# Statistics, softmax order and projection layout in a fused FFN, state-space scan and FFN kernel

## The chip, the cores and the metric

The kernel runs on one core of a Trainium2 chip. Its time is the device time of one launch in microseconds. The times given are the median of several runs, beside one more run under the profiler.

## What is computed

Input x is 2 x 2048 tokens of 2048 channels, float32. Three layers follow one another, each with a layernorm (LN) ahead of it and a residual sum behind it:

```
x = x + 0.5 * ffn(LN(x));  x = x + scan(LN(x));  x = x + 0.5 * ffn(LN(x))

def ffn(x):                       # a token is 4 streams of 512
    x_norm = x * rsqrt(mean(x * x) + eps)
    H_res = sinkhorn(x_norm @ W_res.T + base_res)      # 4 x 4 a token, 50 iterations, tau 0.1
    H_pre, H_post = softmax(x_norm @ W_pre.T + base), softmax(x_norm @ W_post.T + base)
    H_res = (1 - g) * I + g * H_res
    y = (sum over streams of x * H_pre) @ W_branch     # 512 x 512
    return H_res @ streams(x) + y * H_post

def scan(x):
    xp = x @ x_proj_w.T           # 2048 to 96: 64 for dt, 16 for B, 16 for C
    dt = softplus(xp[:64] @ dt_proj_w + b)
    h = exp(dt * A) * h + dt * B * x;  return h @ C + D * x      # state of 16 a channel
```

## The kernel before, in words

**Stages.** `build` runs four programs in a row: `ffn_program` (ffn1), `project_program`, `scan_program`, `ffn_program` (ffn2). A row is one stream of one token, 512 values; a group is 4 x 128 rows, 128 tokens. There are 32 groups. Each engine runs its instructions in the order in which the program gives them and waits on semaphores (`wait_ge`).

**An FFN program** works in two halves of GH = 16 groups (64 rows a partition, RH).

1. *Logits.* For each pair of groups c (16 pairs), PE transposes the rows (`transpose_rows`, L634), multiplies with the logit weights `wl` (`logit_parts`, L644) and adds four partial sums (`add_parts`, L654). ACT evicts each of these from PSUM: `transposed` (L809), `part_in` (L815), `logits_in` (L819), in the order of `logits_of_pair`. DVE meanwhile takes mean and variance of the rows of the first half by `bn_stats`; from them come a token's scale and shift (`token_variances`, `token_squares`, `token_rows`, with two powers on POOL). PE brings these to the tokens' layout (`values_to_tokens`).
2. *Weights of half 0* (`weights_of(0)` on DVE). A softmax of 8 logits and the log-domain start of Sinkhorn need six functions from ACT. DVE asks through the semaphore `ask` and waits for `given`; ACT serves all six in a row in `softmax_functions(0)`, behind pair 9 (FIRST_PAIRS = 10) and before pair 10. Then `absorb` runs five batches of 10, 10, 10, 10 and 9 iterations on DVE. Each ends with an exchange: DVE asks (L1048), ACT takes a logarithm (L842), DVE updates z (L1050, L1051), ACT takes the exponential (L844). ACT's order says where it serves one: `absorb_functions(0, 0)` behind pair 14, the other four behind the steps of `make_y(0)` that `FIRST_PLACES` names.
3. *make_y(0).* For each group n: PE mixes the streams by H_pre (`pre_mix`, L706), turns the result (`turn`, L714) and multiplies with W_branch (`branch`, L722). ACT evicts the three (L888 turned, L894 branch, L883 pre-mixed). The rows are loaded a second time into `ring`, whose space held the transposed rows until the last `logit_parts`. Between its evictions ACT gathers the statistics of half 1, PER_STEP = 6 row instructions a step: `sum_rows` for rows 16 to 63 (L853), `row_means`, and then `square_rows` for the same 48 (L867). The first 16 rows are done by DVE's `bn_stats` (`early_rows`, L1133).
4. *Half 0's coefficients.* When DVE is through and the squares are done, PE spreads the coefficients over the rows (`coefficients_to_rows`), which needs all evictions of `make_y(0)`.
5. *Weights of half 1, make_y(1) with the mixing of half 0, mixing of half 1.* The same with `softmax_functions(1)`.

**The projection** goes through the 32 groups in blocks of 8 and chunks of 4 (512 tokens). ACT normalises the rows (L208); PE transposes them (L1272, 16 a group); ACT evicts these (L1317) and at the end of a chunk stores 4 MB of `normed` (L1321). Behind each group's transposes PE does a quarter of the projection of the chunk before (`project_part`, L1259): the 96 columns of `wp` are stationary, 512 tokens stream. In the next chunk but one, at group 0, ACT evicts the 96 x 512 result (`projected_chunk`, L1297) and stores it (L1299).

Of the kernel before, what the change touches and what calls it, by code (L numbers as in the profile page):

```python
# [22 lines left out]
P = 128  # L23
# [3 lines left out]
W = D // STREAMS  # L27
# [3 lines left out]
Q = 4  # L31
# [13 lines left out]
NL = 24  # L45
NLP = 32
# [23 lines left out]
EARLY = 16  # L70
SUMMED = RH - EARLY
FIRST_PAIRS = 10
PER_STEP = 6
FIRST_PLACES = {1: 1, 6: 2, 10: 3, 14: 4}
# [183 lines left out]
def first_statistics(nc, e, m, s, rows):  # L258
    nc.vector.memset(m.bn[:, :, :], 0.0).then_inc(s["zeroed"], 1)
    e.wait_ge(s["zeroed"], 1)  # L260
    row_statistics(nc, e, m, s, rows, 0, 0)
# [13 lines left out]
def token_buffers(m, spare):  # L275
# [21 lines left out]
    m.bn_early = take(EARLY * 6).rearrange("p (r s) -> p r s", s=6)  # L297
    m.mvc_late = take(2 * RH).rearrange("p (k r) -> p k r", k=2)
    m.row_sum, m.neg_mean = take(SUMMED), take(SUMMED)
# [53 lines left out]
def ffn_program(nc, tag, s, src, dst, consts, w_logit, base, gate, w_branch, y_rows, spare, xh, following=None):  # L353
# [7 lines left out]
    with ExitStack() as ctx:  # L361
# [23 lines left out]
        lg = m.sb("lg", [P, HALVES * GH, NL])  # L385
# [36 lines left out]
        part_ps, lp = op[0][:, 0:2 * GT], op[1][:, 0:2 * NL]  # L422
        w_sum_ps = turned[:, 0:NLP]
        pre_ps = turned[:, 0:Q * GH * 4]
        off_ps = turned[:, Q * GH * 4:2 * Q * GH * 4]
# [188 lines left out]
        def _(pe):  # L614
# [33 lines left out]
            def add_parts(c):  # L648
# [24 lines left out]
            def pre_to_rows(half):  # L673
# [6 lines left out]
                mm.then_inc(s["pre_full"], 1)  # L680

# [85 lines left out]
            for c in range(pairs + 2):  # L767
# [17 lines left out]
            pe.wait_ge(s["squares"], SUMMED)  # L785
# [7 lines left out]
        def _(act):  # L793
# [37 lines left out]
            def softmax_functions(half):  # L831

                for i, (out, in_, f) in enumerate(
                        [(hp[:, :, :], hp[:, :, :], ACT.Exp)]
                        + [(tmp[:, :, :], z[:, :, :], ACT.Exp), (sm[:, :, :], sm[:, :, :], ACT.Ln)] * 2
                        + [(pr[:, :, :], z[:, :, :], ACT.Exp)]):
                    act.wait_ge(s["ask"], half * ASKS + i + 1)
                    A.activation(out, in_, f).then_inc(s["given"], 1)
# [7 lines left out]
            def sum_rows(begin, end):  # L846

                for r in range(begin, end):
                    if r % Q == 0:
                        act.wait_ge(s["loaded"][r // Q % 2], 16 + (GH + r // Q) // 2 * 16 + 16)  # L850
# [1023 lines left out]
```

## Time and profile before

| what | value |
|---|---|
| median of 3 runs | 3851.61 us (3849.74 to 3858.52) |
| profiled run | 3847.61 us |
| its span, first to last instruction | 3845.8 us |
| granted clock of PE, mean | 0.958 of full |
| busy: PE, DVE, ACT, POOL | 3517.7, 3356.8, 2678.5, 2671.3 us |
| bytes moved by DMA | 450.13 MB, 117 GB/s in the mean |

A row of a timeline gives start, duration, engine, line of the program, operation, the tile written and those read, shapes and count; merged rows are several instructions of a kind in a row. What stands in brackets is the idle time of the engine before it and what ended it. PE is matmul, PEld the load of its stationary operand, DVE VectorE, ACT ScalarE, POOL GpSimd, SP SyncE; a q behind a name is the engine's own queue, as in issuing a DMA. Durations of PE include the time until its last result has landed, so of a run of matmuls the distance from start to start is the pace.

### The profile page before, as it was taken

What the parts mean: (1) busy time and instruction counts of PE and PEld (TensorE: products, weight loads), DVE (VectorE), ACT (ScalarE), POOL (GpSimd) and SP (SyncE); (2) the same over time, 40 slices, a digit from 0 to 9 for tenths busy, and PEclk for the clock granted to TensorE, in tenths of its full rate; (3) what the DMA queues carried; (4) which work ended last, traced back from release to release, by engine and by line L of the source; (5) the groups of instructions that cost most, each with busy time, mean ns of one, the idle gap of its engine ahead of it and who ended that gap; (6) DMA issues with size and microseconds to landing.
All of it is one profiled execution on the core that took longest, in us unless ns stands there. A gap on an engine that the chain in (4) does not pass through costs nothing. (4 is left out here: it accounts for less than half of the span.)

```text
span 3845.8 us, 100478 instructions
## 1 busy us (share of the span) xinstructions
PE 3517.7 (91%) x33384; PEld 2544.3 (66%) x33384; DVE 3356.8 (87%) x5333; ACT 2678.5 (70%) x5398; POOL 2671.3 (69%) x2449
## 2 busy tenths in 40 slices
PE   7868768899999999999999999999999999888695
PEld 6423134478777878787777877787777777664231
DVE  7789453399999999999999999999999999887891
ACT  5665477577777777777777777777677777557554
POOL 0012100199999999999999999999999999800121
PEclk9989879899999999999999999999999999989898
DMA  8549798522122122112212211211221111195487
GB/s 310 198 144 314 263 352 305 148 70 59 43 63 66 37 56 65 51 36 67 65 37 54 74 44 31 81 54 40 60 65 43 37 40 42 41 313 200 144 309 260
DMA packets 397751, 450.13 MB, mean 117 GB/s; under 512 B 83341, under 2 KB 215053, under 8 KB 396941
## 3 DMA queue, kind: packets, MB, share of 16 engines
q1 hardware_dynamic: 292254, 338.48, 29.2%
q10 hardware_dynamic: 105008, 105.40, 8.2%
q8 instruction: 274, 4.49, 0.5%
q14 instruction: 215, 1.76, 0.1%
HBM read 291.24 MB, written 152.57 MB: 115 GB/s over the span
## 5 line engine op out<-in xcount | busy, mean ns | idle before, releaser
L1691 POOL TENSOR_TENSOR scan_ch<-scan_hs,scan_c_bc 128x512 f32<-128x512 f32 x2048 | 2532.0, 1282 | 185.3 <-DMA scan_c_bc<-projected 115.1
L1652 DVE TENSOR_TENSOR_SCAN scan_hs<-scan_decay,scan_h_last,scan_bx 128x512 f32<-128x512 f32 x2048 | 2439.2, 1259 | 26.3 <-PE scan_bx L1734 23.1
L1515 ACT ACTIVATE scan_decay<-scan_neg_dt,scan_a_pos 128x512 f32<-128x512 f32 x2048 | 1407.7, 712 | 0.3 <-DVE scan_hs L1652 0.2
L1734 PE MATMUL scan_bx<-scan_b_diag,scan_u_time 64*128 64x128 f32 x16384 | 1196.8, 286 | 20.4 <-DVE scan_hs L1652 14.9
L1760 PE MATMUL scan_acc<-spare_spare,scan_ch 128*128 128x128 f32 x8192 | 1192.5, 282 | 16.3 <-POOL scan_ch L1691 10.9
L1734 PEld LDWEIGHTS scan_bx<-scan_b_diag,scan_u_time 64*128 64x128 f32 x16384 | 1001.1, 188 | 285.1 <-DVE scan_hs L1652 162.5
L1760 PEld LDWEIGHTS scan_acc<-spare_spare,scan_ch 128*128 128x128 f32 x8192 | 885.0, 141 | 259.7 <-POOL scan_ch L1691 95.5
L573 POOL TENSOR_TENSOR ffn_pre_blk<-ffn_const,ffn_ms_pre 128x128 f32<-128x128 f32 x64 | 27.9, 439 | 400.4 <-PE ffn_xp L706 263.3
L1485 ACT ACTIVATE scan_ln1p<-scan_work 128x512 f32<-128x512 f32 x128 | 76.8, 600 | 312.6 <-PE scan_work L1711 312.6
L722 PE MATMUL ffn_yp<-ffn_wb,ffn_y_slots 128*128 128x512 f32 x512 | 249.9, 634 | 8.0 <-ACT ffn_y_slots L894 8.0
L580 POOL TENSOR_TENSOR ffn_mix_blk<-ffn_const,ffn_ms 128x32 f32<-128x32 f32 x256 | 56.6, 252 | 219.4 <-PE ffn_op L757 127.1
L1502 ACT ACTIVATE scan_u_time<-scan_turned_u 128x512 f32<-128x512 f32 x128 | 76.5, 597 | 148.7 <-PE scan_turned_u L1717 148.7
L722 PEld LDWEIGHTS ffn_yp<-ffn_wb,ffn_y_slots 128*128 128x128 f32 x512 | 99.0, 204 | 115.6 <-issue 102.8
L168 DVE BATCH_NORM_STATS2 carried_bn<-carried_rows x128 | 78.3, 680 | 92.7 <-DMA carried_rows<-x 90.1
L567 POOL TENSOR_TENSOR spare_spare<-spare_spare,ffn_const 128x16 f32<-128x16 f32 x4 | 11.6, 2897 | 203.8 <-DVE spare_spare L326 203.8
L1540 ACT ACTIVATE scan_b_diag<-spare_spare 128x64 f32<-128x64 f32 x448 | 152.8, 341 | 0.0
L1711 PE MATMUL scan_work<-spare_spare 65*128 65x512 f32 x256 | 132.5, 598 | 4.9 <-DVE spare_spare L1625 4.9
L1528 ACT ACTIVATE scan_h_last<-scan_hs,scan_keep_now 128x4 f32<-128x4 f32 x256 | 75.4, 295 | 83.7 <-DVE scan_hs L1652 79.4
L1753 PE MATMUL scan_acc<-scan_x_blk,spare_spare 128*128 128x512 f32 x256 | 131.0, 594 | 0.0
L925 ACT ACTIVATE spare_spare<-ffn_op,ffn_ms_off 128x512 f32<-128x512 f32 x160 | 96.7, 692 | 38.0 <-PE ffn_op L757 30.6
L1272 PE MATMUL project_tp<-project_const,carried_rows 128*128 128x128 f32 x512 | 74.2, 308 | 50.0 <-ACT project_xT L1317 33.0
L1259 PE MATMUL project_pp<-project_xT,project_wp 128*96 128x512 f32 x256 | 116.1, 599 | 0.0
(235 smaller groups left out, 3661.6 us busy)
## 6 DMA issues: line engine op xcount, KB each, us to landing
carried_rows<-x_dram SPq DMA_DIRECT2D x32, 1024.0 KB, 6.4
ffn_ring<-x_dram SPq DMA_DIRECT2D x32, 1024.0 KB, 5.8
carried_rows<-x SPq DMA_DIRECT2D x32, 1024.0 KB, 9.4
normed<-project_xT ACTq DMA_DIRECT2D x8, 4096.0 KB, 18.5
spare_spare<-normed SPq DMA_DIRECT2D x128, 256.0 KB, 2.7
scan_x_blk<-x SPq DMA_DIRECT2D x128, 256.0 KB, 2.7
x<-scan_o_sb ACTq DMA_DIRECT2D x128, 256.0 KB, 2.2
ffn_rows<-x SPq DMA_DIRECT2D x32, 1024.0 KB, 6.6
```

What stands on the lines that cost most here:

```text
L168: V.bn_stats(m.bn[:, bass.ds(r, 1), :], rows[:, bass.ds((b % 2) * R + r, 1), :]).then_inc(s["bn"], 1)
L722: mm = PE.matmul(yp[:, :], xpT[:, k * GT:(k + 1) * GT], wb[:, k, :], start=(k == 0), stop=(k == KB - 1))
L925: A.activation(out_rows(n)[:, r, :], banks_of(n)[r][:, :], ACT.Identity, bias=ms_off[:, r, n:n + 1]).then_inc(s["o_out"], 1)
L1259: mm = PE.matmul(pp[c % 2][:, :], wp[:, d, :], xT[:, d, c % 2, :], start=(d == 0), stop=(d == DT - 1))
L1515: A.activation(decay[:, n % RSLOTS, :], neg_dt[:, j % 2, :], ACT.Exp, scale=a_pos[:, j % DT, n:n + 1]).then_inc(s["decay"], 1)
L1540: A.activation(b_diag[:, par, p, a, :, e], lane_mask[:, :], ACT.Copy, scale=b_time[:, par, a, 2 * p + e:2 * p + e + 1]).then_inc(s["b_diag ...
L1652: V.tensor_tensor_scan(hs[:, n % HSLOTS, :], decay[:, n % RSLOTS, :], bx[n // 2 % 2][:, n % 2::2], h_last[:, j % DT, n:n + 1], ALU.mult, A ...
L1691: POOL.tensor_tensor(ch[:, n % GSLOTS, :], hs[:, n % HSLOTS, :], c_bc[:, par, n, :], ALU.mult).then_inc(s["scaled"], 1)
L1711: PE.matmul(z[:, :], wdt[:, j % DT, :], dt_in[:, par, :], start=True, stop=True).then_inc(s["z"], 1)
L1734: mm = PE.matmul(bx[p % 2][:, first:first + P], u_time[rows, j % 2, a, :], b_diag[rows, par, p, a, :, :].rearrange("p t e -> p (t e)"), st ...
L1753: PE.matmul(acc[h][:, :], ident[:, :], x_blk[:, h, :, :].rearrange("p a c -> p (a c)"), start=False, stop=False).then_inc(s["x_used"], 1)
L1760: mm = PE.matmul(acc[j % 2][:, a * P:(a + 1) * P], ch[:, n % GSLOTS, a * P:(a + 1) * P], ident[:, :], start=False, stop=(n == S - 1 and a ...
```

## The change

**Statistics of half 1.** A row of ones is added to the logit weights (NS = 25 columns), so that the logits of a token carry its sum. PE spreads these to the rows by 16 matmuls (`means_to_rows`) ahead of `make_y(0)`; ACT scales them (`row_means`, now at step 0). `sum_rows` and DVE's `early_rows` go; all 64 rows are squared by ACT around the token's mean, 4 a step. **Softmax functions.** FIRST_PAIRS is 9; the six functions of half 0 are put around pair 9's evictions (`weights_exp`, `sums_log` twice, `matrix_exp`), `absorb_functions(0, 0)` goes behind pair 13, and `FIRST_PLACES` changes. On PE `values_to_tokens(0)` stands behind pair 8's transposes and `add_parts(7)` behind it. Half 1 keeps its order. **Projection.** The tokens are stationary and the 96 columns of `wp` stream: a part is 16 products, giving 128 tokens x 96. ACT evicts a chunk of these (`projected_tokens`), PE transposes them back to 96 x 512 (`turn_back`, behind group 1's part), and ACT evicts and stores that (`projected_chunk`, at group 2). The memset of the projection's `bn` moves by a few instructions.

```diff
+NS = NL + 1
...
-EARLY = 16
-SUMMED = RH - EARLY
-FIRST_PAIRS = 10
-PER_STEP = 6
-FIRST_PLACES = {1: 1, 6: 2, 10: 3, 14: 4}
+PER_STEP = RH // GH
+FIRST_PAIRS = GH // 2 + 1
+FIRST_PLACES = {0: 1, 4: 2, 8: 3, 13: 4}
...
-                    mm = PE.matmul(lp[:, g * NL:(g + 1) * NL], m.part_sb[:, g * GT:(g + 1) * GT],
-                                   local_mask[:, 0:NL], start=True, stop=True)
+                    mm = PE.matmul(lp[:, g * NS:(g + 1) * NS], m.part_sb[:, g * GT:(g + 1) * GT],
+                                   local_mask[:, 0:NS], start=True, stop=True)
...
+            def means_to_rows():
+
+                pe.wait_ge(s["lg_in"], HALVES * GH // 2)
+                for q in range(Q):
+                    for r in range(Q):
+                        part = slice(r * TPR, (r + 1) * TPR)
+                        mm = PE.matmul(mean_ps[part, q * GH:(q + 1) * GH], sel[part, q * TPR:(q + 1) * TPR],
+                                       lg[part, GH:2 * GH, NL], start=True, stop=True)
+                mm.then_inc(s["mean_full"], 1)
...
-                if c >= 2:
+                if c >= 2 and c != FIRST_PAIRS:
                     add_parts(c - 2)
                 if c == FIRST_PAIRS - 1:
                     values_to_tokens(0)
-                if c == FIRST_PAIRS + 1:
+                    add_parts(c - 1)
+                if c == FIRST_PAIRS + 2:
                     pre_to_rows(0)
             pe.wait_ge(s["weights"], 64)
+            means_to_rows()
             make_y(0)
             wait_for_banks(0)
...
+            def weights_exp(half):
+                act.wait_ge(s["ask"], half * ASKS + 1)
+                A.activation(hp[:, :, :], hp[:, :, :], ACT.Exp).then_inc(s["given"], 1)
+
+            def sums_log(half, k):
+                act.wait_ge(s["ask"], half * ASKS + 2 + 2 * k)
+                A.activation(tmp[:, :, :], z[:, :, :], ACT.Exp).then_inc(s["given"], 1)
+                act.wait_ge(s["ask"], half * ASKS + 3 + 2 * k)
+                A.activation(sm[:, :, :], sm[:, :, :], ACT.Ln).then_inc(s["given"], 1)
+
+            def matrix_exp(half):
+                act.wait_ge(s["ask"], half * ASKS + 6)
+                A.activation(pr[:, :, :], z[:, :, :], ACT.Exp).then_inc(s["given"], 1)
...
+            def row_means():
+
+                act.wait_ge(s["mean_full"], 1)
+                by_group = mean_ps.rearrange("p (q g) -> p g q", q=Q)
+                A.activation(m.neg_mean.rearrange("p (g q) -> p g q", q=Q), by_group,
+                             ACT.Copy, scale=-1.0 / D).then_inc(s["means"], 1)
+                A.activation(m.mvc_late[:, 0, :].rearrange("p (g q) -> p g q", q=Q), by_group,
+                             ACT.Copy, scale=2.0 / D).then_inc(s["means"], 1)
+                act.wait_ge(s["means"], 2)
...
             def square_rows(begin, end):
...
+                    A.activation(junk[r % len(junk)][:, :], xh[:, r, :], ACT.Square, bias=m.neg_mean[:, r:r + 1],
...
-                        statistics(n * PER_STEP, (n + 1) * PER_STEP)
+                        if n == 0:
+                            row_means()
+                        square_rows(n * PER_STEP, (n + 1) * PER_STEP)
...
-            softmax_functions(0)
-            for c in range(FIRST_PAIRS, pairs):
+            logits_of_pair(FIRST_PAIRS - 1, 0)
+            logits_in(FIRST_PAIRS - 2)
+            weights_exp(0)
+            transposed(FIRST_PAIRS, FIRST_PAIRS % 2, 0)
+            sums_log(0, 0)
+            transposed(FIRST_PAIRS, FIRST_PAIRS % 2, 1)
+            part_in(FIRST_PAIRS - 1)
+            sums_log(0, 1)
+            matrix_exp(0)
+            for c in range(FIRST_PAIRS + 1, pairs):
                 logits_of_pair(c, c % 2)
-                if c == pairs - 2:
+                if c == pairs - 3:
                     absorb_functions(0, 0)
             logits_in(pairs - 2)
...
-            early_rows(0, 1)
             token_squares(V, dve, stat, m, s, 0)
-            early_rows(1, 2)
             token_rows(V, dve, stat, m, s, 0)
-            early_rows(2, 4)
-            dve.wait_ge(s["bn"], RH + EARLY)
-            combine_halves(V, stat, m, m.bn_early, m.mvc_late[:, 0, 0:EARLY], m.mvc_late[:, 1, 0:EARLY])
...
+        tok_sb = f.xn[:, 1, 0:CG * NP].rearrange("p (a n) -> p a n", n=NP)
         tp = [m.ps(f"tp{i}", [P, W]) for i in range(4)]
-        pp = [m.ps(f"pp{i}", [NP, T]) for i in range(2)]
+        pp = [m.ps(f"pp{i}", [P, CG * NP]) for i in range(2)]
+        back = m.ps("back", [NP, T])
         block = ctx.enter_context(nc.Block())
...
-                                   start=(d == 0), stop=(d == DT - 1))
+                    pe.wait_ge(s["tok_in"], c + 1)
+                for d in range(DT):
+                    mm = PE.matmul(pp[c % 2][:, part * NP:(part + 1) * NP], xT[:, d, c % 2, part * GT:(part + 1) * GT],
+                                   wp[:, d, :], start=(d == 0), stop=(d == DT - 1))
                 if part == CG - 1:
                     mm.then_inc(s["proj_full"], 1)
+
+            def turn_back(c):
+
+                pe.wait_ge(s["tok_in"], TWO + c + 1)
+                pe.wait_ge(s["proj_in"], c + 1)
+                for a in range(CG):
+                    mm = PE.transpose(back[:, a * GT:(a + 1) * GT], tok_sb[:, a, :], ident)
+                mm.then_inc(s["back_full"], 1)
...
+                    if n >= 2 * CG and g % CG == 1:
+                        turn_back(n // CG - 2)
             for part in range(CG):
                 project_part(CHUNKS - 1, part)
+                if part == 1:
+                    turn_back(CHUNKS - 2)
+            turn_back(CHUNKS - 1)
 
         @block.scalar
...
-            def projected_chunk(c, h):
+            def projected_tokens(c, h):
                 act.wait_ge(s["proj_full"], c + 1)
+                act.wait_ge(s["back_full"], c)
+                A.activation(tok_sb[:, :, :].rearrange("p a n -> p (a n)"), pp[h][:, :],
+                             ACT.Copy).then_inc(s["tok_in"], 1)
+
+            def projected_chunk(c):
+                act.wait_ge(s["back_full"], c + 1)
                 act.wait_ge(s["sent"], (c + 1) * 16)
-                A.activation(proj[:, :], pp[h][:, :], ACT.Copy).then_inc(s["proj_in"], 1)
-                act.wait_ge(s["proj_in"], TWO + c + 1)
+                A.activation(proj[:, :], back[:, :], ACT.Copy).then_inc(s["proj_in"], 1)
+                act.wait_ge(s["proj_in"], ONE + c + 1)
                 act.dma_start(projected[:, bass.ts(c, T)], proj[:, :]).then_inc(s["sent"], 16)
...
+                        if g == 2 and not first:
+                            projected_chunk(c - 2)
                         for k in range(KB):
                             act.wait_ge(s["tp_full"], n * KB + k + 1)
                             if g == 0 and k == 0:
                                 if not first:
-                                    projected_chunk(c - 2, h)
+                                    projected_tokens(c - 2, h)
...
-            projected_chunk(CHUNKS - 2, 0)
-            projected_chunk(CHUNKS - 1, 1)
+            for c in (CHUNKS - 2, CHUNKS - 1):
+                projected_tokens(c, c % 2)
+                projected_chunk(c)
```

## Rows read from the trace of the kernel before


**Rows 1.** Busy time by stage: stretch, its length, PE, PEld, DVE, ACT, POOL, clock, DMA share, GB/s

```profile
133.00:249.00 116.00, 92.37 (x322) 36.01 (x322) 93.62 (x432) 92.78 (x250) 6.08 (x14) 0.90 0.64 214
...
530.00:640.00 110.00, 93.64 (x408) 56.13 (x407) 66.45 (x157) 86.09 (x145) 4.91 (x3) 0.92 0.98 351
...
640.00:726.00 86.00, 77.61 (x315) 41.99 (x312) 0.00 (x0) 53.75 (x93) 0.00 (x0) 0.98 0.59 210
...
3492.00:3604.00 112.00, 88.32 (x322) 34.37 (x322) 91.95 (x426) 92.54 (x250) 6.45 (x14) 0.94 0.66 219
```

**Rows 2.** Timeline of the first FFN around the first softmax

```profile
71.71 0.63 DVE L349 STREAM_TRANSPOSE spare_spare<-spare_spare 128x64 f32<-128x64 f32 x4
...
75.55 0.52 PEld L654 LDWEIGHTS ffn_op<-ffn_const,spare_spare 128*128 128x128 f32 x4 [0.41 <-issue]
...
78.53 0.56 DVE L996 TENSOR_TENSOR ffn_lg<-ffn_lg,ffn_tokens 128x384 f32<-128x384 f32 x1
...
89.55 1.06 ACT L809 ACTIVATE ffn_ring<-ffn_op 128x512 f32<-128x512 f32 x2
...
90.27 1.94 PE L634 MATMUL ffn_op<-ffn_const,carried_rows 128*128 128x128 f32 x8 [10.97 <-ACT ffn_ring L809]
```

**Rows 3.** Timeline of DVE: ends of batches (L1048) and updates of z after ACT's logarithm (L1050)

```profile
121.65 0.42 DVE L1050 TENSOR_TENSOR ffn_z_pr<-ffn_z_pr,ffn_luv 128x256 f32<-128x256 f32 x1 [7.42 <-ACT ffn_luv L842]
...
147.91 0.55 DVE L1048 RECIPROCAL ffn_uv<-ffn_sm 128x64 f32<-128x64 f32 x1
...
157.25 0.63 DVE L1050 TENSOR_TENSOR ffn_z_pr<-ffn_z_pr,ffn_luv 128x256 f32<-128x256 f32 x1 [8.79 <-ACT ffn_luv L842]
...
183.17 0.55 DVE L1048 RECIPROCAL ffn_uv<-ffn_sm 128x64 f32<-128x64 f32 x1
...
215.15 0.42 DVE L1050 TENSOR_TENSOR ffn_z_pr<-ffn_z_pr,ffn_luv 128x256 f32<-128x256 f32 x1 [1.32 <-ACT ffn_luv L842]
...
237.96 0.55 DVE L1048 RECIPROCAL ffn_uv<-ffn_sm 128x64 f32<-128x64 f32 x1
```

**Rows 4.** ACT's groups of instructions by shape, 137 to 249 us

```profile
L867 ACT ACTIVATE ffn_op<-carried_rows,spare_spare 128x512 f32<-128x512 f32 x48 | 32.6, 679 | 0.0
```

**Rows 5.** Busy time in one step of make_y(0) with six squares

```profile
203.73:210.00 6.27, 5.15 (x21) 2.01 (x21) 6.27 (x31) 5.88 (x16) 0.41 (x1) 1.00 0.64 210
```

**Rows 6.** Timeline of make_y(0), PE and ACT

```profile
136.59 1.94 PE L706 MATMUL ffn_xp<-ffn_ring,ffn_pre_blk 128*32 128x512 f32 x8 [4.16 <-issue]
...
147.00 0.59 ACT L853 ACTIVATE ffn_op<-carried_rows 128x512 f32<-128x512 f32 x1
...
150.91 1.07 PE L706 MATMUL ffn_xp<-ffn_ring,ffn_pre_blk 128*32 128x512 f32 x8
...
155.92 1.06 PE L706 MATMUL ffn_xp<-ffn_ring,ffn_pre_blk 128*32 128x512 f32 x8
...
247.62 0.58 ACT L894 ACTIVATE ffn_y_slots<-ffn_yp 128x512 f32<-128x512 f32 x1
```

**Rows 7.** Line L1259's weight loads: duration min/median/max ns, first and last start us

```profile
L1259 PEld LDWEIGHTS project_pp<-project_xT,project_wp x256: 163/163/284, 537.6 to 721.6; 128*96 128x96 f32 x128
```

**Rows 8.** Timeline of the projection, ACT's queue, PE and ACT

```profile
586.49 7.52 ACTq L1299 DMA_DIRECT2D projected<-project_proj  x1
...
642.07 2.95 ACTq L1299 DMA_DIRECT2D projected<-project_proj  x1
...
693.20 1.91 PE L1272 MATMUL project_tp<-project_const,carried_rows 128*128 128x128 f32 x16
...
705.30 17.33 PE L1259 MATMUL project_pp<-project_xT,project_wp 128*96 128x512 f32 x40
...
722.67 0.59 ACT L1297 ACTIVATE project_proj<-project_pp 96x512 f32<-96x512 f32 x1 [13.14 <-PE project_pp L1259]
```

**Rows 9.** Timeline of the second FFN: second exchange, end of make_y(0)

```profile
3513.28 0.43 DVE L1050 TENSOR_TENSOR ffn_z_pr<-ffn_z_pr,ffn_luv 128x256 f32<-128x256 f32 x1 [7.13 <-ACT ffn_luv L842]
...
3602.84 0.58 ACT L894 ACTIVATE ffn_y_slots<-ffn_yp 128x512 f32<-128x512 f32 x1
```

More of the change, by code:

```diff
@@ L784, in _ @@
             pre_to_rows(1)
-            pe.wait_ge(s["squares"], SUMMED)
+            pe.wait_ge(s["squares"], RH)
             make_y(1)
@@ L844, in absorb_functions @@
                 A.activation(pr[:, :, :], z[:, :, :], ACT.Exp).then_inc(s["given"], 1)
[L846 to L850, printed above, removed]
-                    if r >= EARLY + len(junk):
-                        act.wait_ge(s["sums"], r - EARLY - len(junk) + 1)
-                    A.activation(junk[r % len(junk)][:, :], xh[:, r, :], ACT.Identity,
-                                 accum_out=m.row_sum[:, r - EARLY:r - EARLY + 1]).then_inc(s["sums"], 1)
-            def row_means():
-                act.wait_ge(s["sums"], SUMMED)
-                A.activation(m.neg_mean, m.row_sum, ACT.Copy, scale=-1.0 / W).then_inc(s["means"], 1)
-                A.activation(m.mvc_late[:, 0, EARLY:RH], m.row_sum, ACT.Copy, scale=2.0 / W).then_inc(s["means"], 1)
+            def row_means():
+                act.wait_ge(s["mean_full"], 1)
[4 more added lines that the diff above has]
+                             ACT.Copy, scale=2.0 / D).then_inc(s["means"], 1)
                 act.wait_ge(s["means"], 2)
@@ L864, in square_rows @@
                 for r in range(begin, end):
-                    if r >= EARLY + len(junk):
-                        act.wait_ge(s["squares"], r - EARLY - len(junk) + 1)
-                    A.activation(junk[r % len(junk)][:, :], xh[:, r, :], ACT.Square, bias=m.neg_mean[:, r - EARLY:r - EARLY + 1],
+                    if r >= len(junk):
+                        act.wait_ge(s["squares"], r - len(junk) + 1)
+                    A.activation(junk[r % len(junk)][:, :], xh[:, r, :], ACT.Square, bias=m.neg_mean[:, r:r + 1],
                                  accum_out=m.mvc_late[:, 1, r:r + 1]).then_inc(s["squares"], 1)
-            def statistics(begin, end):
-                for i in range(begin, end):
-                    if i < SUMMED:
-                        sum_rows(EARLY + i, EARLY + i + 1)
-                        continue
-                    if i == SUMMED:
-                        row_means()
-                    square_rows(EARLY + i - SUMMED, EARLY + i - SUMMED + 1)
             def pre_mixed(n):
@@ L1126, in tokens_in @@
                                         bcast(quad_mask.unsqueeze(2), by_quad), ALU.mult))
-            def early_rows(begin, end):
-                for g in range(begin, end):
-                    dve.wait_ge(s["loaded"][g % 2], 16 + (GH + g) // 2 * 16 + 16)
-                    for q in range(Q):
-                        V.bn_stats(m.bn_early[:, g * Q + q, :], xh[:, g * Q + q, :]).then_inc(s["bn"], 1)
             with dve.Fori(0, GH // 2, 1) as gg:
@@ L1164 @@
                "setup", "sink", "bn", "stat", "ve", "pow", "row",
-               "sums", "means", "squares"]
+               "mean_full", "means", "squares"]
 class ScanInputs:
```

37 lines of the change are left out of this document (15 added, 22 removed).

## The prediction

> **What bounds the kernel now.** I read the table of stages first, because the busy shares of the page are averages over stages with different limits. The scan stage, 726 to 3346 us, isn't touched. What is touched is the first FFN (0 to 499), the projection (499 to 726) and the second FFN (3346 to 3846). In the stretch in which ACT gathers statistics (133 to 249 in the first FFN, a like one in the second) no engine is full: ACT 80%, DVE 81%, PE 80% [rows 1]. So the next view is the timeline of the waits between ACT and DVE. DVE runs the Sinkhorn iterations ("absorb"); after each batch it asks ACT for a logarithm and an exponential, and ACT serves them only where its own order has them.
>
> In rows 2 the reader is to see what the first softmax costs: DVE starts on the weights at 78.53, ACT serves it and does nothing else until the eviction at 89.55, and PE, whose transposes need the banks, has then stood still for 10.97 us. In rows 3: after each batch (L1048) DVE waits for ACT, 7.42, 8.79 and 1.32 us in the rows shown. The first half of the FFN ends when PE's last branch has been evicted (247.62) [rows 6] and the batches and squares are done; there the two chains meet.
>
> In the projection PE alternates 16 transposes and 8 matmuls. From 640 on it is 90% busy with a clock near full [rows 1], transposes and matmuls in turn. Before that, two stalls stand out: issuing the small store of `projected` held ACT's queue 7.52 and 2.95 us [rows 8], right behind the 4 MB store of `normed`.
>
> **First softmax among evictions.** The values of a token's rows are ready at 72.34 (71.71 + 0.63). PE now reaches them a pair earlier, that is before they are ready and not at 76.1 (75.55 + 0.52), so it waits for DVE. From PE's start on them to the first operation on the weights it was 2.4 us (78.53), so that is at 74.75: 3.8 us earlier [rows 2]. From there to the last exponential DVE and ACT hand over as before (11.1 us), plus 0.8 us for two batches of four evictions put between: 86.5 instead of 89.67. Pair 9 is evicted under it, and pair 10 starts at 86.35 instead of 89.55. I take **3.2 us** earlier for all that follows. Removing DVE's 16 early `bn_stats` is costed at nothing: they stood among waits for POOL's two powers and were over before PE's values came. `means_to_rows` (16 matmuls) lies in the 4.16 us that PE waits for the ring's first load [rows 6]; without that cover it costs at most 3.5 (32 instructions at the 0.11 of a weight load, below).
>
> **Second exchange.** ACT's first exchange moves from behind pair 14 to behind pair 13: 112.1 instead of 121.3; DVE's batch, 24.6 us long, is ready at 111.1. So DVE resumes at 112.4 (121.65 before) and needs 26.26 us (121.65 to 147.91) [rows 3], to 139.2. ACT's second exchange stood behind two steps of `make_y` with twelve row sums; it now stands behind step 0 with four squares, 0.68 us each and 0.71 with the readout [rows 4]. Step 0's statistics began at 147.0 [rows 6] and begin 3.2 us earlier, at 143.8; two means 0.4, four squares 2.85: ACT serves at 147.05, DVE resumes at 147.4 instead of 157.25. That is 9.85 us.
>
> **The rest of the first half.** A step with six squares was 6.27 us (203.73 to 210.00, from one eviction of pre-mixed rows to the next); with four ACT needs 4.85. PE's step is 5.01 (150.91 to 155.92) [rows 5, 6]. So steps now go at 5.05, by PE. DVE: 147.4 + 25.9 (157.25 to 183.17) + 0.6 = 173.9, where ACT, done at 168.7, waits 5.2; next 200.5, where ACT waits again. Then five steps of 5.05 take longer than DVE's 22.8 (215.15 to 237.96): the last exchange is at 227.1. Two steps remain: 10.9 us, last eviction at 238.0 instead of 247.62. **FFN 1: -9.6 us.** The stretch from the second exchange to the end costs what it did (90.6 against 90.4): the squares saved are handed to waits for DVE.
>
> FFN 2 has the same pattern: it resumed at 3513.28 and ended at 3602.84, 89.6 us [rows 9]. Its step 0 ran quicker before, so the exchange is 9.1 us earlier, and the stretch is 90.6. **FFN 2: -8.0 us.** Bounds for each: 5 (first softmax gives nothing) and 11. Second halves keep their order and only shift.
>
> **Projection, tokens stationary.** A part was 8 matmul instructions of 512 columns, one each 0.43 us (40 in 17.33) [rows 8], so 3.43 us, or 0.83 ns a column. It becomes 16 products, each two instructions (as the loop over d shows: 40 instructions for five parts of four products), so 32 with 128 columns of weights and 96 moving. No such form is in the trace. From above: load and stream one after the other, 107 + 80 ns. From below: the stream alone, 96 columns, 80 ns. The nearest row is L654, 128-column weights under only 24 columns: four loads in 0.52 us [rows 2]. Less a tail for the last one, somewhat above the 0.163 us that a load of 96 columns lasts [rows 7], they come each 0.11 us. That is the load alone, with the stream under it. Transposes come as fast (16 in 1.91, tail included) [rows 8]. I take 0.109: 3.49 us a part, +0.06.
>
> The Trainium skill ("TensorE: Matmul & The Clock Gate", Part 3, The mechanism) says that a weight load overlaps matmuls in flight "only when row_grp differs". Here the row group is always the same, and by that rule a part would be 6.0 us. The trace doesn't bear it out: L1259 repeats every 0.43 us, exactly its stream, with loads of 0.163 us under it [rows 7, 8].
>
> Added: four transposes back per chunk, 0.44. So a chunk costs PE +0.24 + 0.44 = 0.68, over seven chunks +4.8. ACT's added copy of 128x384 (0.5) lies beside that. At the end the chain from PE's last product (eviction at 722.67 [rows 8]) gets a copy, two handovers and four transposes: 0.5 + 0.2 + 0.6 = +1.3.
>
> Taken away: the small store moves from group 0 of a chunk to group 2, behind PE's turn back. At 586.49 it held ACT until 594.0; in the new order it is issued at about 594. I take both stalls as gone: -7.2 and -2.6, and nothing for the other six. DVE, whose rows ACT needs next, has finished the whole stage by 640 [rows 1], while PE works on to 722, so I let nothing wait in their place. Bounds: from 0 to -9.8.
>
> **Projection: +6.1 - 9.8 = -3.7 us.**
>
> **Sum.** -9.6 - 8.0 - 3.7 = -21.3 on the profiled run of 3847.6 (span 3845.8, 1.8 around it). The median of the runs is 3851.6, 4.0 above, so **3830.3 us**.
>
> **Rivals.**
> 1. *The store's stall only moves.* If a queue stays blocked for as long wherever the small store stands behind the 4 MB one, the projection is +6.1, 9.8 more than forecast: 3840. For: the DMA engines are 98% busy there [rows 1], and the order of the two stores stays. Against: in the new order the small one goes at the time at which the old one came free.
> 2. *Weight loads aren't hidden (slower than before).* 187 ns per instruction, 5.98 us a part, 32 parts: +82, giving about 3910. It decides from 0.13 us per instruction (21.3 / 1024 above 0.109). For it: the form is new, and L654 has too little streaming to tell load from load plus stream (20 ns). Against: L1272 and L1259. This is the skill's rule.
> 3. *The 96-column stream sets the pace.* PE falls to 2.6 us a part. Over 530 to 640 ACT was 78% busy beside PE's 85% [rows 1], so ACT soon holds the pace; I give the tail's four parts 3.5, and 3 of the 4.8 back: 3824.
> 4. *The change gives nothing before make_y.* If clock drops or waits around the interleaved softmax eat the 3.2 us in each FFN and the steps go at 5.3: about -12 in all, 3840.
> 5. *The order costs more than it gives*: an exchange that waits for DVE at places 4 and 8 by 10 instead of 5 us stops PE for so long that its clock falls to the half level (as at 133 to 150), 2 x 5 us in each FFN: around 3849, no change.
>
> **How the numbers follow.** Chances: forecast 0.56, rival 1 0.17, rival 4 0.11, rival 3 0.05, rival 2 0.06, rival 5 0.05. The forecast's own range is 3822 to 3837. The range for 8 in 10 leaves out rival 2 and most of rival 5: it runs from rival 3 with FFNs at their best (3816) to rivals 1 and 4 with a little more (3843). 0.2% is 7.7 us, about what a measurement of this kernel can tell: 3844 and below counts as faster. The forecast and rivals 1, 3 and 4 lie there, less a margin for both mishaps together: 0.88 faster. Rival 5 and that margin: 0.05 same. Rival 2: 0.07 slower.
>
> **What the new profile would show.** First softmax: last exponential near 86.5, pair 10 right behind. Second exchange: the second `z` update near 147.4. DVE's waits for the logarithm: about 1.0, 8, 0.4, 0.4, 3 us. Last branch eviction of the half near 238. PE's step in `make_y` near 5.05. A part of the projection near 3.5 us, and no issue of `projected` over 1 us. The end of the projection relative to its start: about 4 us less. The prediction is wrong if a part takes over 4 us, if PE loses its clock between the interleaved evictions, or if the half's end moves by less than 5 us.

## The result and the profile after

The changed kernel ran in 3828.8 us (median of 7 runs, 3820.6 to 3842.6) against 3852.9 us before (7 runs, 3849.7 to 3860.2): ratio 0.9942, 95% interval 0.9925 to 0.9958, so 16 to 29 us faster. In a second group of runs the same kernel stood at 0.9928 (0.9912 to 0.9944). The profiled execution of after has a span of 3836.0, 9.8 below that of before; its time (3838.2) is the third longest of the seven, so stages are compared below over several profiles.

The first FFN of the changed kernel, the timelines of ACT and DVE (start, duration, engine, line; in brackets the idle time ahead and what ended it). L842 is the first softmax's exponential of the weights, L852 its last one, L828 a pair's logits, L856 the logarithm of an exchange and L1061 DVE's resumption behind it (L1050 in [rows 3]), L892 the eviction of a branch (L894 in [rows 6]):

```profile
75.28 0.21 ACT L828 ACTIVATE ffn_lg<-ffn_op 128x50 f32<-128x50 f32 x1 [4.80 <-PE ffn_op L651]
78.49 0.31 ACT L842 ACTIVATE ffn_hp<-ffn_hp 128x128 f32<-128x128 f32 x1 [3.00 <-DVE ffn_hp L1016]
87.46 0.42 ACT L852 ACTIVATE ffn_z_pr<-ffn_z_pr 128x256 f32<-128x256 f32 x1 [0.68 <-DVE ffn_z_pr L1031]
92.99 0.21 ACT L828 ACTIVATE ffn_lg<-ffn_op 128x50 f32<-128x50 f32 x1 [1.21 <-PE ffn_op L651]
112.90 0.42 DVE L1061 TENSOR_TENSOR ffn_z_pr<-ffn_z_pr,ffn_luv 128x256 f32<-128x256 f32 x1 [0.38 <-ACT ffn_luv L856]
147.46 0.42 DVE L1061 TENSOR_TENSOR ffn_z_pr<-ffn_z_pr,ffn_luv 128x256 f32<-128x256 f32 x1 [8.12 <-ACT ffn_luv L856]
174.15 0.31 ACT L856 ACTIVATE ffn_luv<-ffn_uv 128x128 f32<-128x128 f32 x1 [5.30 <-DVE ffn_uv L1059]
200.49 0.31 ACT L856 ACTIVATE ffn_luv<-ffn_uv 128x128 f32<-128x128 f32 x1 [1.85 <-DVE ffn_uv L1059]
229.02 0.42 DVE L1061 TENSOR_TENSOR ffn_z_pr<-ffn_z_pr,ffn_luv 128x256 f32<-128x256 f32 x1 [4.83 <-ACT ffn_luv L856]
240.18 0.60 ACT L892 ACTIVATE ffn_y_slots<-ffn_yp 128x512 f32<-128x512 f32 x1 [1.04 <-PE ffn_yp L729]
```

The second exchange is 9.8 us earlier than in [rows 3], the end of the half 7.4 us earlier than in [rows 6]. Two kinds of wait are now in turn: DVE waits 8.12 us for ACT, then ACT waits 5.30 and 1.85 us for DVE, then DVE again 4.83.

One of the prediction's own signs of being wrong did show: between the interleaved evictions PE runs at the half level. PE waited 2.99 us for the token values, to 72.94, and then its granted clock was 0.50 (the row's last numbers are clock, DMA share and GB/s, as in [rows 1]):

```profile
75.00:81.00 6.00, 5.29 (x26) 4.92 (x26) 4.72 (x14) 2.47 (x6) 0.00 (x0) 0.50 1.02 360
```

From 84 us on it is full again. In the kernel before, the low clock lay behind PE's standstill instead (0.60 from 90 to 95). It did not take the gain away: the experiment on the first softmax (e4) below finds the gain there.

Projection, PE and ACT's queue (L1261 the products with tokens stationary, L1271 the turn back, L1282 the transposes, L1321 the issue of the small store, L1345 that of the 4 MB store):

```profile
655.48 3.71 PE L1261 MATMUL project_pp<-project_wp,project_xT 128*128 128x96 f32 x32
659.03 0.60 PE L1271 MATMUL project_back<-project_const,spare_spare 128*96 128x128 f32 x4
659.47 1.91 PE L1282 MATMUL project_tp<-project_const,carried_rows 128*128 128x128 f32 x16
661.21 3.71 PE L1261 MATMUL project_pp<-project_wp,project_xT 128*128 128x96 f32 x32
589.24 1.04 ACTq L1321 DMA_DIRECT2D projected<-project_proj  x1
624.11 0.38 ACTq L1345 DMA_DIRECT2D normed<-project_xT  x1
635.78 0.35 ACTq L1321 DMA_DIRECT2D projected<-project_proj  x1
670.61 0.38 ACTq L1345 DMA_DIRECT2D normed<-project_xT  x1
```

A part goes from 655.48 to 659.03, 3.55 us, and the issues that took 7.52 and 2.95 us in [rows 8] are gone. The loads of 128 columns run wholly under streams of 96, with the row group the same in all of them; the line's summary (duration min/median/max in ns, first and last start in us):

```profile
L1261 PEld LDWEIGHTS project_pp<-project_wp,project_xT x1024: 190/192/337, 530.0 to 706.3; 128*128 128x128 f32 x171
L1261 PE MATMUL project_pp<-project_wp,project_xT x1024: 248/275/421, 530.2 to 706.4; 128*128 128x96 f32 x171
```

### The profile page after: what moved, and what is told of

Its sections match the earlier page's. It is cut to its first block and busy times, and to the rows that moved or that the text cites. A ratio compares the mean times of both kernels' runs of the same rounds, so it can differ in the third digit from the quotient of the medians.

```text
span 3836.0 us, 101988 instructions
## 1 busy us (share of the span) xinstructions
PE 3525.0 (92%) x34248; PEld 2622.9 (68%) x34248; DVE 3336.6 (87%) x5291; ACT 2645.6 (69%) x5278; POOL 2670.3 (70%) x2449
## 5 line engine op out<-in xcount | busy, mean ns | idle before, releaser
L564 POOL TENSOR_TENSOR spare_spare<-spare_spare,ffn_const 128x16 f32<-128x16 f32 x4 | 11.6, 2897 | 188.2 <-DVE spare_spare L322 188.2
L1261 PE MATMUL project_pp<-project_wp,project_xT 128*128 128x96 f32 x1024 | 118.9, 275 | 0.0
L1261 PEld LDWEIGHTS project_pp<-project_wp,project_xT 128*128 128x128 f32 x1024 | 117.5, 193 | 0.0
```

Source lines behind the costliest of these rows:

```text
L1261: mm = PE.matmul(pp[c % 2][:, part * NP:(part + 1) * NP], xT[:, d, c % 2, part * GT:(part + 1) * GT], wp[:, d, :], start=(d == 0), stop=(d ...
```

## The experiments

Nine more kernels ran, and the changed kernel and the kernel before once more each, in three groups. Each group had its own runs of the kernel before; the ratio is always to those. The stages of one profile each are cut at ACT's first normalisation, at DVE's clearing of the scan's state and at its clearing at the start of FFN 2. Times in us:

| kernel | ratio (95%) | median | FFN 1 | projection | scan | FFN 2 |
|---|---|---|---|---|---|---|
| before, first profile | 1 | 3852.9 | 499.4 | 226.6 | 2630.2 | 489.6 |
| e8_before_again | 0.9998 (0.9989-1.0006) | 3852.0 | 497.0 | 231.8 | 2632.4 | 489.2 |
| changed | 0.9942 (0.9925-0.9958) | 3828.8 | 490.4 | 220.9 | 2642.0 | 482.7 |
| e5_after_again | 0.9928 (0.9912-0.9944) | 3821.2 | 486.6 | 216.3 | 2635.7 | 479.9 |
| e1_ffn_only | 0.9946 (0.9932-0.9960) | 3836.2 | 488.2 | 220.2 | 2635.5 | 485.5 |
| e2_proj_only | 0.9954 (0.9940-0.9967) | 3845.2 | 496.9 | 220.8 | 2635.8 | 489.8 |
| e3_store_later | 0.9958 (0.9944-0.9971) | 3842.2 | 496.3 | 211.9 | 2632.9 | 490.7 |
| e4_softmax_row | 0.9941 (0.9927-0.9954) | 3838.2 | 488.4 | 218.2 | 2642.1 | 487.3 |
| e6_places | 0.9901 (0.9881-0.9922) | 3816.5 | 479.4 | 219.2 | 2647.3 | 470.1 |
| e7_places_store | 0.9866 (0.9851-0.9881) | 3799.9 | 477.0 | 208.5 | 2632.3 | 469.3 |
| e9_pad16 | 0.9946 (0.9934-0.9959) | 3838.2 | 490.9 | 217.8 | 2648.9 | 479.4 |
| e10_pad48 | 0.9907 (0.9889-0.9925) | 3822.3 | 488.0 | 215.5 | 2636.0 | 481.7 |
| e11_proj_only_pad16 | 0.9969 (0.9955-0.9984) | 3848.7 | 494.4 | 219.1 | 2645.7 | 490.5 |

### The FFN stages alone (e1) and the projection alone (e2)

e1: the changed kernel with the old `project_program`. e2: the kernel before with the new one.

> Both FFN stages as in the changed kernel, the projection stage as before (tokens streaming 512 wide, the small store issued in the first group of a chunk). Theory: the two parts add up. The FFN stages give what the sum said, 9.6 + 8.0 = 17.6 us, so about 3835 against 3853 before; the first FFN stage ends near 490 on its clock (before 499.4), the projection keeps its two long issues of the small store (7 to 8 us and about 3 us) and takes as long as before. Rival: the projection's new order gives most of the gain seen in the medians (24 us), and this kernel is only 8 to 10 us faster.

> Both FFN stages as before, the projection stage as in the changed kernel (tokens stationary, turned back, small store two groups later; the clearing of the projection's statistics tile moves to the end of the FFN stage with it). Theory: +6.1 for the part and the turn back, -9.8 for the two stalls of the issue, together -3.7 us, so 3849; in the profile the stage from the first normalise to the scan's table load is 4 to 6 us shorter and no issue of the small store is over 1.5 us. Rival, the stall only moves to another issue on ScalarE's queue: +6 us, 3859.

e1 is 15 to 26 us faster than before: the FFN stages give what was forecast (17.6), within that interval. Its projection, in the old order, took only 220.2, because its stalls were short in that execution; the row of the old order's issue (L1299) in e1, and those of the kernel before in its second profile (e8):

```profile
577.21 4.06 ACTq L1299 DMA_DIRECT2D projected<-project_proj  x1
```

```profile
585.50 7.87 ACTq L1299 DMA_DIRECT2D projected<-project_proj  x1
641.96 4.41 ACTq L1299 DMA_DIRECT2D projected<-project_proj  x1
```

So the stall is real in the old order and varies: 10.5 us in all in the first profile, 12.3 in the second, 5.1 in e1. e2 is 13 to 23 us faster, far more than the 3.7 expected; its own profile shows 6 to 11 us in the projection against the two profiles of before, and nothing against e1 (220.8 and 220.2). The rest of its median is left open, since the kernel before was not profiled in that group. The surprise is the sum: the two parts alone give 21 and 18 us, together only 22 to 28. Something of 10 to 17 us is lost when both are there; with the intervals of all four ratios the loss is uncertain by some 9 us, but it is not nothing.

### The small store alone (e3)

```
     A.activation(proj[:, :], pp[h][:, :], ACT.Copy).then_inc(s["proj_in"], 1)
+def send_chunk(c):
     act.wait_ge(s["proj_in"], TWO + c + 1)
     act.dma_start(projected[:, bass.ts(c, T)], proj[:, :]).then_inc(s["sent"], 16)
...
+if g == 2 and not first:
+    send_chunk(c - 2)
```

> The kernel before with one edit: the copy out of the projection's accumulator stays in the first group of a chunk, the issue of the small store comes two groups later, as in the changed kernel; the matmuls keep weights of 96 columns and streams of 512 tokens. Theory: the stalls are the order's, not the layout's: -9.8 us, so 3843, and the layout with tokens stationary costs 6 us on top. Rival, the stalls go only because chunks take longer in the new layout: the issue still blocks for 7 us somewhere, and the time stays within 2 us of before.

Right in direction, larger in size: 11 to 22 us faster than before, its projection 211.9, shorter than any with tokens stationary. ACT's queue in e3 (L1301 the small store, L1325 the 4 MB one):

```profile
625.43 0.38 ACTq L1325 DMA_DIRECT2D normed<-project_xT  x1
632.72 3.47 ACTq L1301 DMA_DIRECT2D projected<-project_proj  x1
643.78 0.38 ACTq L1325 DMA_DIRECT2D normed<-project_xT  x1
670.30 0.38 ACTq L1325 DMA_DIRECT2D normed<-project_xT  x1
```

Two chunks take 44.87 us here (625.43 to 670.30) although one issue still blocks for 3.47: behind group 2 it has cover. With tokens stationary two chunks take 46.50 (624.11 to 670.61 above), and the old order without a stall took 46.32 in e1 (from 642.45 to 688.77), but 47.26 in the kernel before:

```profile
659.17 0.38 ACTq L1321 DMA_DIRECT2D normed<-project_xT  x1
706.43 0.38 ACTq L1321 DMA_DIRECT2D normed<-project_xT  x1
```

So the late issue is worth 0.7 to 1.2 us a chunk even where nothing stalls, and the new layout costs 0.8 us a chunk: the layout takes back about what the order gives, and the gain of this part is the stalls.

What makes an issue block was not tested. It is not the place behind the 4 MB store alone: in the kernel before, the third such issue stands as close behind it (686.54 and 690.96) and took 0.35 us. The two that blocked lie where the DMA engines are near full (98% from 530 to 640, 59% from 640 on [rows 1]) or just behind.

### The first softmax in one row (e4)

```
+sums_log(0, 0)
+sums_log(0, 1)
+matrix_exp(0)
 transposed(FIRST_PAIRS, FIRST_PAIRS % 2, 0)
-sums_log(0, 0)
 transposed(FIRST_PAIRS, FIRST_PAIRS % 2, 1)
 part_in(FIRST_PAIRS - 1)
-sums_log(0, 1)
-matrix_exp(0)
```

> The changed kernel with the first softmax's six functions of ScalarE in one row again, ahead of pair 10's evictions, all else as changed. Theory: this part of the change is worth 3.2 us in each FFN stage, because everything behind it (first exchange at 112, second at 147) comes 3.2 us later: +6.4 us against the changed kernel, about 3835. Rival: the exchange at 147 waits for ScalarE's order at the start of the branch loop anyway and absorbs part of it; then at most +3 us.

By its ratio no difference can be told (0.9941 against 0.9942 and 0.9928, each +-0.0015, so -5 to +10 us). Inside the profile it can. The pairs' logits in e4, ahead of the softmax and behind it:

```profile
66.88 0.21 ACT L828 ACTIVATE ffn_lg<-ffn_op 128x50 f32<-128x50 f32 x1 [1.39 <-PE ffn_op L651]
94.31 0.21 ACT L828 ACTIVATE ffn_lg<-ffn_op 128x50 f32<-128x50 f32 x1 [1.39 <-PE ffn_op L651]
```

27.4 us, where the interleaved order takes 23.0 (69.99 to 92.99, the row of 92.99 above). The same two pairs in the kernel before:

```profile
70.37 0.21 ACT L819 ACTIVATE ffn_lg<-ffn_op 128x48 f32 x1 [1.78 <-PE ffn_op L654]
96.44 0.21 ACT L819 ACTIVATE ffn_lg<-ffn_op 128x48 f32<-128x48 f32 x1 [1.88 <-PE ffn_op L654]
```

This stretch is 22.4 to 23.7 us (mean 22.9) in the five profiles of the changed FFN and 26.1 to 28.0 (mean 27.2) in the five of the old one; e4 is among the old ones. So at its own place the interleaving is worth 4 to 5 us. Less of it arrives: from the first of these rows to the second exchange e4 takes 81.1 us (66.88 to 147.94) against 77.6 in the mean of the five, 3.5 more, and to the end of the half 2.0 more. FFN 1 as a whole is no longer than theirs (488.4 and 488.8), although its first of these logits came only 1 us sooner; FFN 2 is 5.5 us longer than their mean (481.8) and 1.8 longer than the longest (485.5). What the piece is worth in a whole stage is thus not settled by this one profile.

### The places of the exchanges (e6) and the best version (e7)

```
-FIRST_PLACES = {0: 1, 4: 2, 8: 3, 13: 4}
+FIRST_PLACES = {4: 2, 9: 3, 13: 4}
     pre_turned(n)
+    if half == 0 and n == 0:
+        absorb_functions(0, 1)
```

The fourth exchange also moves, by one group (8 to 9). e7 has e3's projection stage besides.

> The changed kernel once more, on the chip and in the rounds of the next three. Theory: what differs between two profiles of one code lies in the loads of the first 60 us, in the issues of the small store and in the waits for a load at the first chunks of each of the scan's eight blocks, some 3 to 6 us in each; so the FFN stages repeat within 3 us from the second exchange on, the scan stage lies between 2630 and 2643, and the median is 0.994 +- 0.002 of before. Rival: the scan stage is 2642 in every profile of the changed FFN stages (it was in two of three, against 2630 to 2636 in the three with the old ones), which would be a cost of the change of 5 to 8 us that the prediction did not have.

> The changed kernel with the first half's exchanges at other places: the second one right behind the first turned branch input (some 7 us earlier, where VectorE has been waiting), the third after group 4, the fourth after group 9 (was 8), the fifth after group 13. Theory: VectorE's chain then runs from 139 without its wait of 8 us, so ScalarE's waits of 5.3 and 1.9 us at the third and fourth exchange go: about 7 us in each FFN stage, -14 us against the changed kernel, near 3824 on a chip where before has 3860; last branch eviction at 233 instead of 240. Rival: the branch loop is bound by TensorE's 5.0 us a step and ScalarE's waits lie beside it, or the wait only moves to the fifth exchange: at most -4 us.

> The kernel of the run before, with the projection stage in the old layout (weights of 96 columns, streams of 512 tokens) and its small store issued two groups later. Theory: a block of two chunks takes 44.9 us where the new layout took 46.6, over seven chunks and the tail some 6 to 7 us: the projection stage at 212 instead of 219 to 221, so another -7 us. Rival: in the FFN stages' new order the loads come at other times and the stage gives less than 3 us.

> The kernel before once more. Theory: its FFN stages repeat within 3 us (497.5 and 490), the projection lies between 220 and 227 by the length of the small store's issues, which varies from execution to execution, and the scan stage between 2630 and 2643. Rival (see the first run of this group): the scan stage stays under 2636 with the old FFN stages.

e6, the second, third and fourth exchange and the end of the half:

```profile
137.63 0.43 DVE L1063 TENSOR_TENSOR ffn_z_pr<-ffn_z_pr,ffn_luv 128x256 f32<-128x256 f32 x1 [1.11 <-ACT ffn_luv L856]
165.26 0.42 DVE L1063 TENSOR_TENSOR ffn_z_pr<-ffn_z_pr,ffn_luv 128x256 f32<-128x256 f32 x1 [1.22 <-ACT ffn_luv L856]
191.92 0.31 ACT L856 ACTIVATE ffn_luv<-ffn_uv 128x128 f32<-128x128 f32 x1 [0.30 <-DVE ffn_uv L1061]
230.13 0.60 ACT L892 ACTIVATE ffn_y_slots<-ffn_yp 128x512 f32<-128x512 f32 x1 [1.05 <-PE ffn_yp L729]
```

From the first exchange (109.89; 109.71 in e5) to the end of the half it is 120.2 us against 127.9 (237.60 in e5). The 8 us that DVE waited at the second exchange were not idle time beside the path: they came back as ACT's waits at the third and fourth. FFN 1 is 7.2 and FFN 2 9.8 us shorter than in e5. The ratio fell by 0.0027, 10 us, which its interval hardly tells from nothing; e6's scan stage, 11.6 us longer than e5's, stands against it. e7 adds the old layout with the late store: its projection is 10.7 us shorter than e6's (7 expected), its scan stage 15.0 us, and the kernel runs in 3799.9, 46 to 57 us below before, the fastest here.

The rival about the scan stage held half: e5, e4 and e6 had 2635.7, 2642.1 and 2647.3, and the old FFN stages stay below 2636. But so do e1 and e7, which have the new FFN stages and the old projection.

### The scan stage that nobody touched (e9, e10, e11)

TensorE in the scan, at the loop's first return, in the kernel before (`issue` in brackets: the engine stood still without a wait that the profile shows):

```profile
1404.38 0.80 PE L1745 MATMUL scan_acc<-spare_spare,scan_xn_d 128*128 128x128 f32 x4 [2.72 <-issue]
1405.11 2.08 PE L1734 MATMUL scan_bx<-scan_b_diag,scan_u_time 64*128 64x128 f32 x16
1408.63 1.16 PE L1734 MATMUL scan_bx<-scan_b_diag,scan_u_time 64*128 64x128 f32 x16
```

and in the changed kernel, with the matmuls' groups up to the second standstill:

```profile
1390.21 0.73 PE L1770 MATMUL scan_acc<-spare_spare,scan_xn_d 128*128 128x128 f32 x4 [3.19 <-issue]
1390.87 2.08 PE L1759 MATMUL scan_bx<-scan_b_diag,scan_u_time 64*128 64x128 f32 x16
1392.89 1.65 PE L1785 MATMUL scan_acc<-spare_spare,scan_ch 128*128 128x128 f32 x8
1394.47 1.16 PE L1759 MATMUL scan_bx<-scan_b_diag,scan_u_time 64*128 64x128 f32 x15
1398.29 0.37 PE L1759 MATMUL scan_bx<-scan_b_diag,scan_u_time 64*128 64x128 f32 x1 [2.67 <-issue]
1398.59 1.97 PE L1785 MATMUL scan_acc<-spare_spare,scan_ch 128*128 128x128 f32 x8
```

Every profile has the first standstill (2.5 to 3.2 us). The second, 43 matmul instructions behind it (4 + 16 + 8 + 15), is, among the ten profiles up to e8, only in the four of programs with both changed parts, at both returns of the loop and at the same instruction (1.1 to 4.2 us). Groups behind it run at half pace (8 in 1.97 us, 1.09 at full clock); the granted clock from 1398 to 1404 was 0.50. e9 and e10 are the changed kernel, e11 is e2, with N products ahead of the loop (16, 48 and 16):

```
+for _ in range(N):
+    PE.matmul(acc[0][:, 0:P], ident[:, :], ident[:, :], start=True, stop=True)
```

> The changed kernel with 16 products of the identity matrix put on TensorE ahead of the scan stage's loop (their result is never read; they take about 2 us that the wait for the first load covers). Found so far: in all four profiles of programs that have both the new FFN stages and the new projection, TensorE stands still for 2 to 4 us without a wait, one product before the end of a group of 16, some 8 us after each of the loop's two returns; in none of the six profiles of programs that have only one of the two, or neither. The program with the new projection alone has 16 products fewer ahead of the loop. Theory: the place of the loop's code decides it, so with 16 more the standstill at that product goes or stands at another product, where it may be covered by a wait. Rival: it comes from what the two changed parts do (the loads' times, memory), and stays where it is.

> As the run before with 48 products ahead of the loop. Theory: the standstill is not one product before the end of that group; if it is gone, the scan stage is back at 2630 to 2636 and the kernel 4 to 8 us faster than the changed one, near 0.992 of before. Rival: as above, scan stage 2636 to 2647.

> The FFN stages of before, the new projection, and 16 such products ahead of the scan's loop, so that the loop's code begins after as many products as in the changed kernel. Theory: the standstill appears here, though nothing of the FFN stages is changed: TensorE stops for 2 to 4 us without a wait one product before the end of a group some 8 us after each return of the loop, and the kernel is 4 to 8 us slower than the same without the 16 products. Rival: no standstill, time as without them.

What the expectations call products of a group of 16 are the profile's matmul instructions. e11, where nothing but the count of instructions ahead of the loop differs from e2:

```profile
1394.34 1.11 PE L1771 MATMUL scan_acc<-spare_spare,scan_xn_d 128*128 128x128 f32 x4 [2.78 <-issue]
1395.38 2.08 PE L1760 MATMUL scan_bx<-scan_b_diag,scan_u_time 64*128 64x128 f32 x16
1397.39 1.21 PE L1786 MATMUL scan_acc<-spare_spare,scan_ch 128*128 128x128 f32 x8
1398.53 1.16 PE L1760 MATMUL scan_bx<-scan_b_diag,scan_u_time 64*128 64x128 f32 x15
1403.07 0.27 PE L1760 MATMUL scan_bx<-scan_b_diag,scan_u_time 64*128 64x128 f32 x1 [3.38 <-issue]
```

The standstill appears at exactly the same instruction, the scan stage goes from 2635.8 to 2645.7, and the ratio from 0.9954 to 0.9969, which the intervals don't tell apart. In e9 it has moved up, to 13 matmul instructions behind the loop's return, 30 earlier, and it is longer:

```profile
1390.49 1.11 PE L1772 MATMUL scan_acc<-spare_spare,scan_xn_d 128*128 128x128 f32 x4 [3.00 <-issue]
1391.53 1.43 PE L1761 MATMUL scan_bx<-scan_b_diag,scan_u_time 64*128 64x128 f32 x9
1399.08 1.22 PE L1761 MATMUL scan_bx<-scan_b_diag,scan_u_time 64*128 64x128 f32 x7 [6.11 <-issue]
```

In e10 there is none at the first return and one of 1.32 us at the second; the scan stage is 2636.0 and the ratio 0.9907: 15 us better than e9's in the same group, clear of both intervals, and some 8 to 13 us better than the changed kernel's in the other groups, with work added. That the place of the loop's code decides is thus shown.

The traces show more than that. The row of e10's standstill, and a third, short one in the changed kernel, behind the rows shown above:

```profile
2047.96 0.77 PE L1787 MATMUL scan_acc<-spare_spare,scan_ch 128*128 128x128 f32 x5 [1.32 <-issue]
1413.13 0.71 PE L1759 MATMUL scan_bx<-scan_b_diag,scan_u_time 64*128 64x128 f32 x7 [0.27 <-issue]
```

Count all of TensorE's recorded instructions, matmuls, weight loads and those of its queue. A product ahead of the loop is then four (two loads, two matmuls). The second standstill stands 91 or 92 instructions behind the first in the five profiles that have it at this place, and 27 or 28 in e9, which is 16 x 4 = 64 less. In e10, with 48 x 4 = 192 more, it would stand ahead of the loop; the one of 1.32 us stands at 156, which is 92 - 192 + 256. And the third one (0.27 to 0.95 us, at one of the two returns in the profiles of the changed kernel, e4, e5 and e6) stands exactly 256 behind the second. So TensorE is held up at steps of 256 instructions of its program, the longer the sooner behind the return: 6.11 and 4.46 us at 28, 1.09 to 4.17 at 92, 1.32 or nothing at 156. That its code is being fetched there is inferred; no row shows the fetch. The Trainium skill ("Runtime: NRT & Kernel Launch", Instruction fetch mechanics) says that instructions are refilled in blocks of 256 and that a taken branch out of the window forces a fetch before execution goes on. The first standstill at each return, a second one that moves with the code and the step of 256 agree with that.

The six profiles with a second standstill have a scan stage of 2643.6 in the mean, the seven without (e10 among them) 2633.6. Single stages overlap (2635.7 in e5, with it; 2636.0 in e10, without), because the loads at other chunks vary too. The chunks behind the returns tell the two kinds apart: DVE's scans of a chunk take 20.08 us as a rule, and the two chunks behind each return together 15.5 to 22.2 us more than that in these six, 7.5 to 10.0 in the seven.

## Why the prediction was right, and where only its sum was

The forecast was 3830.3 and the median 3828.8. Its FFN steps held; in the projection a size was off, and a cost in the scan that it didn't have hid that. Over the two profiles of the kernel before and the two of the changed kernel the four stages changed by -9.7, -10.6, +7.5 and -8.1 us, -20.8 in all; the forecast had -9.6, -3.7, 0 and -8.0, -21.3 in all. That the sum came out this close is luck: two misses of 7 us cancelled.

- **First softmax, 3.2 us.** The direction was right; the last exponential was forecast at 86.5 and came at 87.46. Between the same two pairs' logits it gave 4.2 us in the mean of five profiles each. PE's clock, which the prediction named as a sign of being wrong, did fall to 0.50 between the evictions (75 to 81 us), without taking this away.
- **`means_to_rows` at nothing.** Right: its matmuls took 0.46 us at 130.03, and PE still waited 3.04 us for the ring's load behind them.
- **Second exchange, -9.85.** 147.4 forecast, 147.46 measured. Over five profiles each the mean went from 155.9 to 145.5.
- **Waits for the logarithm 1.0, 8, 0.4, 0.4, 3.** Measured 0.38, 8.12, 0.38, 0.38, 4.83; ACT waited 5.30, as forecast. PE's step was 5.02 (153.57 to 158.59), forecast 5.05. The half ended at 240.18, not 238.0: the last exchange was 1.6 us later than I had it.
- **FFN 1 -9.6, FFN 2 -8.0.** Means over five profiles with the old and five with the new stages: 496.8 to 488.8 and 490.0 to 481.8, so -8.0 and -8.2.
- **"The squares saved are handed to waits for DVE".** Right (from the second exchange to the end of the half 92.7 us, 90.4 before; no run takes the new statistics back alone), and e6 shows that it was a choice of the order: with the second exchange 7 us earlier they are a gain of 7 to 10 us in each stage.
- **Weight loads hidden, 3.49 us a part.** 3.55 measured, 0.111 us an instruction. Rival 2 is refuted, and with it, for this form, the rule of the Trainium skill ("TensorE: Matmul & The Clock Gate", Part 3, The mechanism) that loads overlap only when the row group differs. Rival 3 too: products with 96 columns streaming come at the pace of the transposes with 128 (16 in 1.74 us, 0.109 each), so the stream of 80 ns doesn't set it.
- **Projection +6.1 - 9.8 = -3.7.** The step that failed in size. The stage went from 226.6, 231.8 and 220.2 (before, e8, e1; mean 226.2) to a mean of 218.5 over eight profiles: -7.7, or -2 to -13 by which single profile of the old order it is held against. The stalls were taken from one execution, and "nothing for the other six" was wrong: a late issue gains 0.7 to 1.2 us a chunk without a stall. Against that the layout costs 0.8 a chunk (forecast 0.68) and 2.3 in the tail, from the last 4 MB store to the stage's end (19.6 to 21.9; forecast 1.3); e6 against e7 puts it at 10.7 in all, e3 against e2 at 8.9, where 6.1 was forecast.
- **The scan stage "isn't touched".** True of its code, false of its time: +7 to +10 us by where the code lies. Without it the changed kernel runs as e10 does: 29 to 43 us below before by its ratio, 27 by its profile's stages against the mean of the two of before. The forecast would then have been some 6 to 13 us too high.
- **Rival 1** (the stall only moves) is refuted for the new order: the longest issue in eight profiles is 1.04 us. In the old layout with the late issue (e3, e7) 1.3 to 3.5 us of it stay. **Rival 4** (-12 in all) and **rival 5** (no gain): refuted by the FFN stages; PE's clock did fall at ACT's wait (0.64 from 169 to 180), but each stage still gained 8.

## What to carry to other kernels

When a wait is removed, ask who waits next and move that exchange too: the change gave 8 us a stage with the exchanges at its places and 17 to 21 with the second one right behind the first turned input (and the fourth a group later). Split a change of two parts before keeping both: here the store's place was the gain and the layout beside it a loss of 9 to 11 us. And compare the stages that you did not touch: where a loop's code lies can move by an edit far ahead of it.

## What was not expected of the hardware

- The place of a long loop's code in TensorE's program moves the time: 16 products ahead of the loop brought a second standstill (3.38 and 2.62 us in e11, then groups at half pace), 16 more made it 6.11 and 4.46 us (e9), 48 more left 1.32 us at one return (e10). The standstills move with the code and stand 256 recorded instructions apart.
- The issue of a small store some 4 us behind a 4 MB one held ScalarE's queue for 4.1 to 7.9 us at one place of the old order and 1.0 to 4.4 at the next, from execution to execution, and for 0.35 at a third, as close behind its 4 MB store.
- Loads of 128 columns under streams of 96 repeat every 0.111 us, each lasting 0.192 us by the records: they overlap each other and the streams.
